# A decoder layer in fp32: the second pass of self-attention loads its transposed rows instead of making them

### What is the reference?

```python
def reference(x, ctx_2048, mask_Bx1x2048_fk1, L0_attn_w_q, L0_attn_w_kv, L0_attn_w_dense, ...):
    x = x + _L0_attn_ref(_layernorm(x, axis=-1), L0_attn_w_q, L0_attn_w_kv, L0_attn_w_dense)
    x = x + _L0_xattn_ref(_layernorm(x, axis=-1), ctx_2048, mask_Bx1x2048_fk1, mask_Bx1x2048_fk1, ...)
    x = x + _L0_ffn_ref(_layernorm(x, axis=-1), ...)
    return x

def _L0_attn_ref(x, w_q, w_kv, w_dense):          # HEADS, GROUPS, KVC = 16, 4, 128
    q = jnp.einsum('bsh,he->bse', x, w_q).reshape(b, sq, GROUPS, HPG, KVC)
    kv = jnp.einsum('bsh,he->bse', x, w_kv)
    k, v = jnp.split(kv, 2, axis=-1)
    ...
    scores = jnp.einsum('bqgpd,bkgd->bgqpk', q, k) * (SCALE / LAYER_INDEX)
    scores = jnp.where(causal[None, None, :, None, :], scores, -jnp.inf)
    probs = jax.nn.softmax(scores, axis=-1).astype(x.dtype)
    ctx = jnp.einsum('bgqpk,bkgd->bqgpd', probs, v).reshape(b, sq, HEADS * KVC)
    return jnp.einsum('bse,eh->bsh', ctx, w_dense)
```

### Which lines change?

The first pass writes the two split, transposed tiles `xT` of each group to a DRAM tensor as it makes them. For the groups of the second pass, nothing is normalised, transposed, copied or subtracted; the tiles are loaded from that tensor as soon as the last query product of the group before has been made. `given` is true where the next group's tiles are loaded, `made` where they are made. The counts of the semaphores are kept by plain increments. Before `xT` is overwritten in the first pass, ScalarE and VectorE wait for its store.

```diff
+        def given(kind, half):
+            return kind == "turn" or half == 1 and kind != "last"
+
+        def made(kind, half):
+            return kind == "plain" and half == 0
...
                 def body(t, kind, half):        # SyncE
-                    if kind != "last":
+                    if kind == "plain" and half == 0:
                         wait_alone(sp, xn_done, TB * (t + 1), (consts, 6))
-                        nxt = 0 if kind == "turn" else t + 1 - half * PAIRS
-                        sp.dma_start(x_in[:], tokens(x_rows, nxt)).then_inc(x_loaded, 16)
+                        sp.dma_start(x_in[:], tokens(x_rows, t + 1)).then_inc(x_loaded, 16)
+                    if half == 0:
+                        wait_alone(sp, proj_low, FILLS * t + KT, (consts, 6))
+                        for i in range(2):
+                            sp.dma_start(xT_pairs[t, i], xT[i][:].bitcast(F32)).then_inc(xT_stored, 16)
...
                     if kind == "turn":
-                        sp.wait_ge(proj_filled, FILLS * (t + 1))
+                        sp.wait_ge(xT_stored, 32 * PAIRS)
+                    if given(kind, half):
+                        wait_alone(sp, proj_filled, FILLS * (t + 1), (consts, 6))
+                        for i in range(2):
+                            sp.dma_start(xT[i][:].bitcast(F32), xT_pairs[t + 1 - PAIRS, i]).then_inc(xT_loaded, 16)
+                    if kind == "turn":
                         load_weights(1, QUERY)
...
-                        if u == TB + 3 and kind != "last":      # GpSimd
+                        if u == TB + 3 and made(kind, half):
                             norm_scale(t + 1)
...
+                        if u == UNITS - 1 and given(kind, half):    # ScalarE
+                            act.wait_ge(proj_filled, FILLS * (t + 1) + KT)
+                            act.sem_inc(proj_high, KT)
-                        if u in XT_STEPS and not last:
+                        if u in XT_STEPS and made(kind, half):
+                            if u == UNITS - 2:
+                                act.wait_ge(xT_stored, 32 * (t + 1))
...
-                        if not last:                            # VectorE
+                        if made(kind, half):
...
-                        if not last:
-                            if u in XT_STEPS:
-                                xT_low(t + 1, *XT_STEPS[u])
+                        if made(kind, half) and u in XT_STEPS:
+                            if u == UNITS - 2:
+                                dve.wait_ge(xT_stored, 32 * (t + 1))
+                            xT_low(t + 1, *XT_STEPS[u])
+                        if u == UNITS - 1 and given(kind, half):
+                            dve.wait_ge(proj_high, FILLS * (t + 1) + KT)
+                            dve.sem_inc(proj_low, KT)
...
-                        if u in XT_STEPS and not last:          # TensorE
+                        if u in XT_STEPS and made(kind, half):
                             xT_fill(t + 1, *XT_STEPS[u])
+                        if u == UNITS - 1 and given(kind, half):
+                            pe.wait_ge(proj_low, FILLS * (t + 1))
+                            pe.sem_inc(proj_filled, KT)
...
+                    if given(kind, half):
+                        pe.wait_ge(xT_loaded, 32 * (t + 2 - PAIRS))
                     if not last:
                         k_fill(t + 1, 0)
...
+    xT_pairs = nc.dram_tensor("normalised_x_split", [B * S // BANK, 2, P, H // P, BANK], F32, kind="Internal").ap()
```

More of the change, by code:

```diff
@@ L32, in wait_alone, with attention_phase @@
     eng.wait_ge(sem, value)
-def attention_phase(nc, x_rows, w_q, w_kv, w_dense, x1_rows, TOKENS, HIDDEN, SEQ, HEADS, GROUPS):
+def attention_phase(nc, x_rows, w_q, w_kv, w_dense, xT_pairs, x1_rows, TOKENS, HIDDEN, SEQ, HEADS, GROUPS):
     D = P
@@ L112, in attention_phase @@
         xn_done = sem("xn_done")
+        xT_stored = sem("xT_stored")
+        xT_loaded = sem("xT_loaded")
         proj_filled = sem("proj_filled")
@@ L2301, in by_512 @@
         return t.rearrange("(g b) s h -> g (b s) h", b=BANK // S)
-    attention_phase(nc, by_512(x), a_wq, a_wkv, a_wd, by_512(x1), B * S, H, S, HEADS, GROUPS)
+    xT_pairs = nc.dram_tensor("normalised_x_split", [B * S // BANK, 2, P, H // P, BANK], F32, kind="Internal").ap()
+    attention_phase(nc, by_512(x), a_wq, a_wkv, a_wd, xT_pairs, by_512(x1), B * S, H, S, HEADS, GROUPS)
     cross_attention_phase(nc, x1, context, mask, mask_cols, x_wq, x_bq, x_wk, x_bk, x_wv, x_bv, aux, rinv, x2)
```

### What does the profiler show before the change?

The page is one execution under the profiler, slowest core; times in us unless marked ns, Lnnn a source line. Parts: engine busy times, 40 slices in busy tenths (PEclk is TensorE's granted clock), DMA queues, the critical chain, the costliest instruction groups (busy, mean ns, idle before and its releaser), DMA issues. The chain is left out here.

```text
span 3091.0 us, 49889 instructions
## 1 busy us (share of the span) xinstructions
PE 2673.1 (86%) x15042; PEld 1817.1 (59%) x15043; DVE 1925.1 (62%) x3971; ACT 1352.9 (44%) x2725; POOL 1015.4 (33%) x1161
## 2 busy tenths in 40 slices
PE   7999999999999999992888888888889533299997
PEld 6888888888888888881333333333333111166665
DVE  6555555666555555553887778778777458544443
ACT  4333344444333334431566666667666512122221
POOL 1111121221111111213254465455545336522232
PEclk9999999999999999996899999999999866599999
DMA  3111001121111100105677777777677354455554
GB/s 110 41 41 41 17 24 41 41 82 69 42 41 41 41 20 21 41 28 105 100 128 118 126 130 128 120 133 125 123 126 116 68 209 160 167 92 102 99 99 81
DMA packets 140496, 265.50 MB, mean 86 GB/s; under 512 B 39168, under 2 KB 42112, under 8 KB 138896
## 3 DMA queue, kind: packets, MB, share of 16 engines
q1 hardware_dynamic: 114016, 201.88, 30.6%
q0 software_dynamic: 22192, 54.43, 8.7%
q10 hardware_dynamic: 4224, 8.39, 0.7%
HBM read 139.43 MB, written 64.90 MB: 66 GB/s over the span
## 5 line engine op out<-in xcount | busy, mean ns | idle before, releaser
L1389 DVE TENSOR_REDUCE b_negmax<-b_ps_s 128x2 f32<-128x1024 f32 x512 | 618.1, 1221 | 174.7 <-PE b_ps_s L1523 168.7
L1264 ACT ACTIVATE b_probs<-b_ps_s 128x1024 f32<-128x1024 f32 x512 | 516.9, 1021 | 246.4 <-PE b_ps_s L1534 244.5
L255 POOL TENSOR_SCALAR probs<-probs,rinv 128x256 f32<-128x256 f32 x256 | 242.5, 947 | 1100.5 <-DVE rinv L407 1100.5
L1523 PE MATMUL b_ps_s<-b_stack 54*128 54x512 f32 x1024 | 235.6, 457 | 109.9 <-DMA b_stack<-b_split 56.0
L289 ACT ACTIVATE probs<-ps_s,negmax 128x128 f32<-128x128 f32 x256 | 94.2, 368 | 481.7 <-DVE negmax L400 481.7
L1545 PE MATMUL b_ps_o<-b_probs,b_v_stack 128*32 128x512 f32 x2048 | 291.3, 643 | 5.7 <-ACT b_probs L1264 5.6
L1534 PEld LDWEIGHTS b_ps_s<-b_stack 56*128 56x128 f32 x1024 | 98.9, 190 | 326.2 <-issue 176.8
L1534 PE MATMUL b_ps_s<-b_stack 56*128 56x512 f32 x1024 | 257.6, 501 | 32.9 <-DVE b_negmax L1389 16.7
L511 PE MATMUL ps_proj<-xT_h,wq_h 128*128 128x512 f32 x512 | 215.8, 421 | 0.0
L1523 PEld LDWEIGHTS b_ps_s<-b_stack 54*128 54x128 f32 x1024 | 104.7, 201 | 168.0 <-ACT b_probs L1264 78.4
L2140 POOL DMA_INDIRECT out<-e_y,e_place_int x71 | 110.2, 1553 | 279.3 <-DMA out<-e_y,e_place_int 204.6
(11 more groups left out here) (277 smaller groups left out, 6703.9 us busy)
## 6 DMA issues: line engine op xcount, KB each, us to landing
b_stack<-b_split SPq DMA_DIRECT2D x288, 128.0 KB
e_row<-rows_by_expert SPq DMA_DIRECT2D x71, 258.0 KB
x_in<-in_x SPq DMA_DIRECT2D x16, 1024.0 KB, 7.5
x<-acc SPq DMA_DIRECT2D x16, 1024.0 KB, 5.0
b_out_tiles<-row_sum_inverses SPq DMA_DIRECT2D x64, 256.0 KB
b_stack<-b_late SPq DMA_DIRECT2D x96, 128.0 KB
acc<-in_x SPq DMA_DIRECT2D x8, 1024.0 KB, 6.1
acc<-x SPq DMA_DIRECT2D x8, 1024.0 KB, 5.9
```

Source lines behind the costliest of these rows:

```text
L255: nc.gpsimd.tensor_scalar(probs[:, s, P:3 * P], probs[:, s, P:3 * P], rinv[:, s, 1:2], None, ALU.mult).then_inc(probs_done, 1)
L1264: nc.scalar.activation(probs[:, k % 2, p, :, :], ps[:], ACT.Exp, scale=0.25).then_inc(e_done, 1)
L1389: nc.vector.tensor_reduce(negmax[:, k, p, :], ps[:], AX.X, ALU.max, negate=True).then_inc(m_reduced, 1)
L1523: ins = nc.tensor.matmul(ps[:, i, :], stack[rows, quad, 0, p, k * P:(k + 1) * P], stack[rows, quad, 1, p, :], start=True, stop=True)
```

### How fast was the old version?

| | us |
|---|---|
| median of 3 runs | 3093.89 (3093.21 to 3102.15) |
| the profiled execution | 3092.47, its span 3091.0 |
| PE busy in the span | 2673.1 (86%) |
| DVE busy | 1925.1 (62%) |
| ACT busy | 1352.9 (44%) |
| POOL busy | 1015.4 (33%) |

### What did the forecast say?

The prediction took TensorE to bound the kernel where the change acts. From 3093.9 us it took off 12.7 for the transposes and added 1 for the turn, giving 3082.2; it predicted 3082 us, range 3076 to 3091.

### Faster or slower?

Run time stayed within half a per cent, down by 0.35%.

The changed kernel takes 3085.78 us (median of 10 runs, 3081.57 to 3088.29), beside a median of 3096.03 us for the kernel before, timed over 10 runs. The ratio of the means is 0.9965, with a 95% interval of 0.9956 to 0.9974: 10.8 us less, between 8 and 14. One of the ten executions of the kernel before took 5180.3 us; it is counted in the median and not in the ratio. The profiled execution took 3085.17 us, its span is 3083.5 us (before: 3091.0).

The account below looks back on a forecast made before the run.

Parts of the forecast that it names:

- TensorE bounds the stage: Self-attention, 700 to 1160 us: TensorE busy 457.15 of 460 us, so work leaving VectorE, ScalarE and GpSimd is worth nothing by itself.
- The transposes are worth 1.59 us a group: Second pass, TensorE's queue: two steps of eight transposes leave each of eight groups, 0.79 + 0.80 us, 12.7 us in all.
- The loads of the second pass cost nothing: Second pass: two 1 MB loads take at most 15 us of 20.8 available and land about 6 us early.
- The way to 3114 us: Strongest opposing case: loads take 25 us instead of 15, each of eight key products waits 4 us; slower given 0.06.
- The turn costs 1 us: At the turn, wq comes behind the load; its split on ScalarE may hold up TensorE 0 to 2 us, taken as 1.
- The stores of the first pass cost nothing: First pass: the stores have most of a group's time; no cost was put in the sum.

### Why was the prediction right in its time and wrong in four of its terms?

The main cause of the outcome, a ratio of 0.9965 (0.9956 to 0.9974), is that sixteen transposes in each of eight groups left the queue of TensorE, the engine that bounds self-attention. With these transposes put back alone, a steady group (512 tokens, the mean of six in the trace) of the second pass, over the other eight heads, took 84.79 us instead of 83.04 (85.05 before the change), and the kernel had lost its gain (ratio to the one before 0.9997, interval 0.9983 to 1.0012). Over the eight groups these transposes are worth 14.0 us.

**TensorE bounds the stage, and what VectorE, ScalarE and GpSimd lose is worth nothing by itself.** Right in the main: VectorE lost 55 us of work, and the kernel became 10.8 us faster. Not quite in the second half of the sentence: with the load, the statistics and the normalisation of the next rows put back alone in the second pass, a steady group took 83.29 instead of 83.04 us. In one step of a group the transposes of the probabilities come up to 0.37 us later when VectorE has that work too, since they wait for GpSimd, which waits for VectorE. This is 0.25 us a steady group, and 1.8 us of the second pass's gain of 15.8 are not the transposes; the prediction had it as zero. The copies and subtractions weren't put back by themselves; the two parts, 1.75 and 0.25 us, sum to 2.00 of the 2.01 us by which a steady group became shorter, so there is little left for them.

**The transposes are worth 1.59 us a group, 12.7 in all.** This term was mis-sized; it measured 1.75 us a group, 14.0 in all. The prediction took the time from the first of the transposes to the next product, 0.79 us at the first of a group's two places. The three transposes of the probabilities ahead of them were issued in 0.25 us when a product followed and in 0.33 to 0.34 us when other transposes did. The difference between the two kernels at one place, from the instructions ahead to the product behind, is 0.87 to 0.88 us.

**The loads of the second pass cost nothing.** Right: the two tiles of 1 MB landed 7.2 to 8.3 us after the first issue (the bound in the prediction was 15), the product that reads them first came 19.1 us or more after it, and no wait of TensorE for them is in the trace. The way to 3114 us, in which they would take 25 us, didn't come about.

**The turn costs 1 us, since the weights wq come behind the loads.** This didn't happen: the turn (the last group of the first pass) became 2.01 us shorter, as much as a steady group of the second. The two loads of wq landed 10.5 and 12.6 us after their issue, and their split on ScalarE began 17.4 us after the later issue, not held up by them.

**The stores of the first pass cost nothing, as they have most of a group's time.** This is the step that failed. A steady group of the first pass took 85.60 us instead of 85.05, 3.3 us over six groups. The stores themselves had time, but they were issued 0.7 us behind the load of the next group's rows and ran together with it. That load landed after 8.1 us instead of 7.5, VectorE waited for it with other work in its queue behind, and a product of TensorE waited for that work. With the stores of the split rows alone added to the kernel before, the first pass had the same cost (85.77 us a group), the second had none (85.04 us), and the kernel took 3100.49 us (ratio 1.0016, 1.0002 to 1.0031). With the stores issued after that load had landed, a group of the first pass took 85.14 us.

Terms: predicted -12.7 + 1 = -11.7 us; measured in the trace of self-attention -15.8 in the eight groups that load the next rows, +3.3 in the first pass, -0.65 before it, together -13.2. What the 0.65 us are no run tells; two executions of one kernel differ by 0.3 to 0.5 us there. The gain of those groups was set 3.1 us too low, 1.0 us was charged at the turn and not found, and the 3.3 us of the first pass were not seen; the first two errors go one way and the third the other, and they cancel in good part. That the sum of -11.7 us came near the measured -10.8 us is therefore partly luck. The rest of the distance between 3082 and 3085.78 us is mostly the start of the sum: it was the median of three executions, 3093.9 us, and over ten the kernel before took 3096.03 us.

**What stays open.** Self-attention ended 13.2 and 12.8 us earlier in two pairs of traces, and the whole time fell by 10.8 us, with an interval of 8 to 14. The stages behind it have the same program and took from 1719.3 to 1728.1 us in eight traces: 1719.9 and 1727.6 with the kernel before, 1725.6 and 1719.3 with the changed one. In one trace of the changed kernel 2.9 us of this went to 7 us at the lower level of TensorE's clock (granted 0.52) in the last products of self-attention; the other trace had 1.00 there. Whether the change makes such a fall more frequent isn't shown. The scatter also hides whether the new tensor in DRAM costs those stages one or two microseconds.

### What carries over to other kernels?

Work that is removed from the engine which bounds a stage is worth its place in that engine's queue, here 14.0 of the 15.8 us that the second pass became shorter; work removed from the other engines gave the other 1.8. Size such work between the instructions that stay, not by the removed ones alone. A transfer that has plenty of time itself may still cost: ask which load runs beside it, who waits for that load in order, and whether the bounding engine waits for them. The repair costs nothing here: with such stores issued only after the awaited load had landed, the trace of self-attention was 2.65 us shorter. The whole time, 3085.07 us, can't show so little.

When a change moves a kernel of 3 ms by 10 us, the length of a repeated group in the trace (here repeatable within some 0.15 us) tells causes apart that the whole time can't.

### What did the runs show of the hardware?

- A transpose of 128x128 fp32 is recorded with 273 ns, but eight in a row start 0.79 us ahead of the next product, and leaving them out gives back 0.87 to 0.88 us, 0.11 us each, at a granted clock of 1.00 (the level of 2.4 GHz). The Trainium skill, in the page "TensorE: Matmul & The Clock Gate", section "Part 4: PE-mode transpose", states about 275 ns for one of 128x128 bf16 in a kernel's context. The record here, in fp32, is near it; what leaving one out gives back is two fifths of its record.
- A load that is issued first was delayed by 0.5 to 0.7 us by two stores of 1 MB issued 0.7 us and more behind it in the same queue: it landed after 8.1 to 8.2 us with them, and after 7.5 to 7.6 us without them or with them issued later. The Trainium skill, in the page "DMA: Bandwidth & Descriptors", section "Issuing engines are not separate DMA queues", says that transfers started by different engines run on the same 16 DMA engines and interleave. Here all three come from one queue, and the later landing fits transfers that interleave.
- A tile of 1 MB with 8 KB in a row for each partition landed 4.8 us after issue, and the second one issued behind it after 6.7 us; x_in, 1 MB in rows of 2 KB, took 7.5 us in the kernel before. No run isolated the length of the rows, and x_in was issued 1 us behind a store of 1 MB, the tiles behind nothing.
- TensorE's clock fell to its lower level (granted 0.52 from 1366 to 1373 us) in one execution of the changed kernel and stayed at 1.00 in another, behind the same waits of TensorE (1.2 and 1.4 us). It cost 2.9 us.
